# First edge layer of a four-layer graph network: reciprocal roots taken once per three groups, a ten-round pipeline, and VectorE copying the own rows out of PSUM

**Trace summary.** How to read it: one execution, slowest core, us unless ns; L and a number is a source line. 1 busy time by engine, 2 the same in 40 slices (tenths; PEclk the granted TensorE clock), 3 DMA queues, 4 the chain that set the end, 5 groups by cost and what they waited for, 6 DMA issues and landing times. The chain is left out here.

```text
span 5658.5 us, 112025 instructions
## 1 busy us (share of the span) xinstructions
PE 4264.5 (75%) x21371; PEld 2801.4 (50%) x21371; DVE 4066.6 (72%) x12862; ACT 3367.8 (60%) x8530; POOL 3466.4 (61%) x3543
## 2 busy tenths in 40 slices
PE   4776999987999979999978887888888872222222
PEld 1223777763444435666646665566656652222221
DVE  6887888888888878888868888788866652222222
ACT  4665999997999977776755555555545541111110
POOL 5762667655444425555536664766567767777777
PEclk9998999998999989999997888778889975555555
DMA  2331666654344336666646776566567762222222
GB/s 66 77 72 54 172 173 174 175 155 97 94 96 94 93 75 146 154 160 157 154 125 185 192 193 171 157 163 159 154 169 182 186 152 53 65 61 69 63 71 54
DMA packets 1179007, 716.06 MB, mean 127 GB/s; under 512 B 907478, under 2 KB 1130978, under 8 KB 1178889
## 3 DMA queue, kind: packets, MB, share of 16 engines
q1 hardware_dynamic: 1065928, 565.81, 36.7%
q0 software_dynamic: 112960, 148.99, 12.8%
HBM read 484.13 MB, written 232.61 MB: 127 GB/s over the span
## 5 line engine op out<-in xcount | busy, mean ns | idle before, releaser
L769 POOL DMA_INDIRECT xs<-t,idx x1176 | 1161.9, 988 | 817.9 <-DMA idx<-at 397.1
L1269 PE MATMUL bank<-ident,msg 128*96 128x128 f32 (+1 forms) x1568 | 305.6, 329 | 869.6 <-ACT msg L1069 777.7
L769 POOL DMA_INDIRECT xs<-c,idx x784 | 763.6, 974 | 294.1 <-issue 232.2
L1069 ACT ACTIVATE msg<-xs,now 128x96 f32<-128x96 f32 x784 | 229.1, 363 | 1081.4 <-DMA xs<-c,idx 722.0
L1269 PEld LDWEIGHTS bank<-ident,msg 128*96 128x96 f32 (+1 forms) x1568 | 216.2, 161 | 1033.0 <-ACT msg L1069 660.0
L1280 PE MATMUL bank<-w,aggT 96*128 96x96 f32 (+1 forms) x3136 | 549.9, 334 | 105.9 <-DVE aggT L1586 105.5
L769 POOL DMA_INDIRECT xd<-in_x_dram,idx x392 | 375.8, 959 | 414.3 <-DVE xn L1656 230.8
L1761 DVE SCALAR_TENSOR_TENSOR y<-bank,now,rows 128x96 f32<-128x96 f32 x392 | 97.2, 310 | 717.7 <-PE bank L1280 717.7
L1280 PEld LDWEIGHTS bank<-w,aggT 96*128 96x128 f32 (+1 forms) x3136 | 516.1, 249 | 132.6 <-issue 89.1
L1586 DVE TENSOR_TENSOR_SCAN aggT<-goes,aggT,bank 96x512 f32<-96x512 f16 (+1 forms) x392 | 495.7, 1265 | 19.4 <-PE bank L1269 19.4
L769 POOL DMA_INDIRECT got<-info_d,idx x392 | 387.6, 989 | 198.7 <-issue 113.0
(11 more groups left out here) (245 smaller groups left out, 10993.2 us busy)
## 6 DMA issues: line engine op xcount, KB each, us to landing
t<-xn SPq DMA_DIRECT2D x294, 192.0 KB
xd<-t SPq DMA_DIRECT2D x294, 192.0 KB, 3.6
goes<-goes_d SPq DMA_DIRECT2D x392, 128.0 KB
xd<-in_x_dram SPq DMA_DIRECT2D x196, 192.0 KB
t<-xo SPq DMA_DIRECT2D x196, 192.0 KB
hd<-t SPq DMA_DIRECT2D x196, 192.0 KB
hs<-t SPq DMA_DIRECT2D x196, 192.0 KB
c<-xn SPq DMA_DIRECT2D x196, 192.0 KB
```

The lines of the kernel that those rows point to most:

```text
L769: nc.gpsimd.indirect_dma_start(out=into, out_offset=None, in_=table, in_offset=bass.IndirectOffsetOnAxis(ap=indices, axis=0)).then_inc(don ...
L1269: ins = nc.tensor.transpose(bank[g.at(2)][0:m, c * P:(c + 1) * P], msg[:, g.at(2), c, 0:m], ident[:])
```

**Timings so far.**

- median of 3 runs: 5657.66 us (5653.59 to 5658.12)
- profiled execution, time / span: 5660.38 us / 5658.5 us
- granted TensorE clock, mean of the execution: 0.847 of full speed
- PE busy: 4264.5 us (75%)
- PE weight loads busy: 2801.4 us (50%)
- VectorE (DVE) busy: 4066.6 us (72%)
- ScalarE (ACT) busy: 3367.8 us (60%)
- GpSimd (POOL) busy: 3466.4 us (61%)
- tanh of the first edge layer, first and last start: 1303.9 us and 2080.7 us

**Reference program.**

```python
h = jnp.maximum(_layernorm(x, axis=-1), 0.0)
edge_input = jnp.concatenate([h[src], edge_attr], axis=-1)
messages = _gelu(edge_input @ mW1 + mb1) @ mW2 + mb2
gates = jax.nn.sigmoid(_gelu(edge_input @ gW1 + gb1) @ gW2 + gb2)
aggregated = jax.ops.segment_sum(messages * gates, dst, num_segments=x.shape[0])
combined = jnp.concatenate([h, aggregated], axis=-1)
update = _gelu(combined @ uW1 + ub1) @ uW2 + ub2
y = h + update
x = x + _standardized(y) * ln_g + ln_b      # mean and variance over the 96 features
...
```

**Modification.**

- The moments of the three kinds of rows go into a tile that holds three groups (36 columns), and `batch_roots` takes the roots of three groups at once, in every third round on VectorE; the moments of `y` join the batch that is made seven rounds after their group's own.
- The lags of the stages grow: the last compute stage moves from round 5 to round 10, and `y` gets a third buffer.
- The copy of the transposed own rows from PSUM to `hdT` moves from ScalarE to VectorE (`own_copy`), at lag 4, which is one round after TensorE's `tr_own` at lag 3, and stands before `times_gate`.
- TensorE's transposes are split into `tr_source` and `tr_own`, and the order of stages within a round changes on all engines.

```diff
--- before.py
+++ after.py
...
+Y_LAG = 7
...
         mv_d = sb("mv_d", [P, 2, 2, GT * G, 3])
         rstd_d = sb("rstd_d", [P, 2, 2, GT * G])
         nmr_d = sb("nmr_d", [P, 2, 2, GT * G])
+        mv_e = sb("mv_e", [P, 2, 3, GT * G, 3])
+        rstd_e = sb("rstd_e", [P, 2, 3, GT * G])
+        nmr_e = sb("nmr_e", [P, 2, 3, GT * G])
         mv_c = sb("mv_c", [P, 2, GT * G, 3])
         rstd_c = sb("rstd_c", [P, 2, GT * G])
...
-        y = sb("y", [P, 2, G, D])
+        y = sb("y", [P, 3, G, D])
...
@@ -656,13 +660,13 @@
                     sp.dma_start(xs[:, g.at(6), :, :], edge_view(x_src, g.j * GE)).then_inc(ph["x_in"][g.at(6)].sem, 16)
                 if ph is e0:
-                    stages = [(gather_idx(ph, plane), 0), (xs_load, 1), (edge_load, 3), (goes_load, 5), (edge_store, done)]
+                    stages = [(gather_idx(ph, plane), 0), (xs_load, 1), (edge_load, 4), (goes_load, 6), (edge_store, done)]
                 else:
                     stages = [(gather_idx(ph, plane), 0), (own_load, 1), (goes_load, 4), (edge_load, 4), (res_load, 5), (home_store, 7), (edge_store, done)]
                 pipelined(sp, EG, stages)
             sp.wait_ge(goes_out, 32)
-            edge_phase(e0, t1, 1, 11)
+            edge_phase(e0, t1, 1, 15)
             for s in range(3):
                 need(sp, e0["x_out"][s], ended(EG, 3, s))
             sp.wait_ge(rows_found, 5)
...
@@ -977,14 +971,28 @@
                     act.wait_ge(end_turned, 1)
                     nc.scalar.activation(carry[:], bank[7][0:D, 0:EG], ACT.Copy).then_inc(carried, 1)
 
+                def scaled_by(into, x, b, q, col):
+                    for c in range(G):
+                        ins = nc.scalar.activation(into[:, c, :], x[:, c, :], ACT.Identity if q == 2 else ACT.Relu,
+                                                   bias=nmr_e[:, b, q, col + c:col + c + 1],
+                                                   scale=rstd_e[:, b, q, col + c:col + c + 1])
+                    return ins
+
+                def edge_norms(g):
+                    b, col = half(g), g.c % GT * G
+                    need(act, ph["root"], ROOT * (g.use(GT) + 1))
+                    need(act, ph["tr_s"], g.j - 2)
+                    scaled_by(hs[:, g.at(3), :, 0:D], xs[:, g.at(6), :, :], b, 0, col).then_inc(ph["norm_s"].sem, 1)
+                    need(act, ph["y"], g.j - 5)
+                    need(act, ph["tr"], g.j - 5)
+                    scaled_by(hd[:, g.at(6), :, :], xd[:, g.at(6), :, :], b, 1, col).then_inc(ph["norm"].sem, 1)
+
                 def norms(g):
-                    need(act, ph["root"], (ROOT if first else ROOT + 1) * (g.j + 1))
+                    need(act, ph["root"], (ROOT + 1) * (g.j + 1))
                     need(act, ph["tr_s"], g.j - 2)
                     normed(hs[:, g.at(3), :, 0:D], xs[:, g.at(6), :, :], g.at(3), 0).then_inc(ph["norm_s"].sem, 1)
-                    if first:
-                        need(act, ph["y"], g.j - 5)
                     need(act, ph["tr"], g.j - 5)
-                    normed(hd[:, g.at(6), :, :], (xd if first else xn)[:, g.at(6), :, :], g.at(3), 1)\
+                    normed(hd[:, g.at(6), :, :], xn[:, g.at(6), :, :], g.at(3), 1)\
                         .then_inc(ph["norm"].sem, 1)
 
                 def evac_s(g):
@@ -993,11 +1001,6 @@
                     if not first:
                         need(act, ph["zh"], g.j - 1)
                     nc.scalar.activation(hsT[0:w, g.at(2), :], bank[0][0:w, :], ACT.Copy).then_inc(ph["evac_s"].sem, 1)
-
-                def evac_d(g):
-                    need(act, ph["tr"], g.j + 1)
-                    need(act, ph["z"], g.j - 5)
-                    nc.scalar.activation(hdT[0:D, g.at(6), :], bank[1][0:D, :], ACT.Copy).then_inc(ph["evac"].sem, 1)
 
                 def hidden(g):
                     if first:
@@ -1038,11 +1041,15 @@
                                          bias=bias[:, 2:3] if first else bias[:, 4:5]).then_inc(ph["g"].sem, 1)
 
                 def edge_y(g):
-                    standard(ph, g, y[:, g.at(2), :, :], 4, 2)
+                    at_roots = g.shift(Y_LAG)
+                    need(act, ph["root"], ROOT * (at_roots.use(GT) + 1))
+                    need(act, ph["yx"], g.j - 1)
+                    scaled_by(yg[:, g.at(2), :, :], y[:, g.at(3), :, :], half(at_roots), 2, at_roots.c % GT * G)\
+                        .then_inc(ph["norm_y"].sem, 1)
 
                 if first:
-                    pipelined(act, EG, [(evac_d, 1), (update_act, 3), (hidden, 1), (edge_y, 4), (half_gate, 1),
-                                        (norms, 0), (evac_s, 0)])
+                    pipelined(act, EG, [(update_act, 5), (edge_y, Y_LAG + 2), (half_gate, 4), (edge_norms, 2),
+                                        (evac_s, 2), (hidden, 3)])
                 else:
                     pipelined(act, EG, [(update_act, 5), (hidden, 3), (drop_copy, 3), (home_act, 2), (norms, 0), (evac_s, 1)])
 
...
@@ -1182,6 +1189,8 @@
                     for c in range(G):
                         ins = nc.tensor.transpose(bank[0][0:w, c * P:(c + 1) * P], hs[:, g.at(3), c, 0:w], ident[:])
                     ins.then_inc(ph["tr_s"].sem, 1)
+
+                def tr_own(g):
                     need(pe, ph["norm"], g.j + 1)
                     need(pe, ph["evac"], g.j if first else g.j - 1)
                     into = bank[1 if first else 1 + 2 * g.at(2)]
@@ -1251,8 +1260,12 @@
                                                (uw2 if first else wu2)[:], start=True, stop=True)
                     ins.then_inc(ph["u"].sem, 1)
 
+                def tr(g):
+                    tr_source(g)
+                    tr_own(g)
+
                 if first:
-                    pipelined(pe, EG, [(hid, 1), (upd_u, 3), (messages, 1), (upd_z, 2), (tr, 0)])
+                    pipelined(pe, EG, [(upd_z, 5), (messages, 4), (hid, 3), (tr_source, 2), (upd_u, 6), (tr_own, 3)])
                 else:
                     pipelined(pe, EG, [(upd_z, 5), (hid, 3), (home_z, 2), (upd_u, 5), (messages, 3),
                                        (home_u, 2), (turn_drop, 2), (tr, 1)])
...
@@ -1501,6 +1515,8 @@
                 def times(g):
                     need(dve, ph["norm_y"], g.j + 1)
                     dve.sem_inc(dve_turn, 1)
+                    if ph is e0:
+                        need(dve, ph["xr"], g.j)
                     nc.vector.tensor_tensor(yx[:], yg[:, g.at(2), :, :], wide(rows[:, 0, :]), ALU.mult)\
                         .then_inc(ph["yx"].sem, 1)
                 return times
@@ -1610,8 +1626,30 @@
                         need(dve, ph["xs"][g.at(6)], landed(g, 6, G))
                         need(dve, ph["x_in"][g.at(6)], landed(g, 6))
                     dve.sem_inc(dve_turn, 1)
+                    if first:
+                        b, col = half(g), g.c % GT * G
+                        pair_stats(xs[:, g.at(6), :, :], mv_e[:, b, 0, col:col + G, :])
+                        pair_stats(xd[:, g.at(6), :, :], mv_e[:, b, 1, col:col + G, :]).then_inc(ph["mx"].sem, 1)
+                        return
                     pair_stats(xs[:, g.at(6), :, :], mv[:, g.at(3), 0, :, :])
-                    pair_stats((xd if first else xn)[:, g.at(6), :, :], mv[:, g.at(3), 1, :, :]).then_inc(ph["mx"].sem, 1)
+                    pair_stats(xn[:, g.at(6), :, :], mv[:, g.at(3), 1, :, :]).then_inc(ph["mx"].sem, 1)
+
+                def own_copy(g):
+                    need(dve, ph["tr"], g.j + 1)
+                    need(dve, ph["z"], g.j - 5)
+                    dve.sem_inc(dve_turn, 1)
+                    nc.vector.tensor_copy(hdT[0:D, g.at(6), :], bank[1][0:D, :]).then_inc(ph["evac"].sem, 1)
+
+                def batch_roots(g):
+
+                    if g.c % GT == GT - 1:
+                        b = half(g)
+                        state = upto(g, EG, (ph["norm"], g.j - 5), (ph["norm_y"], g.j - 5 - Y_LAG), (ph["mx"], g.j + 1),
+                                     (ph["my"], g.j + 1 - Y_LAG))
+                        roots(mv_e[:, b, :, :, :].rearrange("p q c f -> p (q c) f"),
+                              scratch(3 * GT * G) + (rstd_e[:, b, :, :].rearrange("p q c -> p (q c)"),
+                                                     nmr_e[:, b, :, :].rearrange("p q c -> p (q c)")),
+                              state, ph["root"], ROOT * g.use(GT))
 
                 def spread(g):
                     need(dve, ph["tr"], g.j + 1)
@@ -1641,15 +1679,17 @@
 
                 def new_y(g):
                     need(dve, ph["u"], g.j + 1)
-                    need(dve, ph["norm_y"], g.j - 1)
+                    need(dve, ph["norm_y"], g.j - 2)
                     dve.sem_inc(dve_turn, 1)
-                    nc.vector.tensor_tensor(y[:, g.at(2), :, :], hd[:, g.at(6), :, :], tok(bank[7]), ALU.add)\
+                    nc.vector.tensor_tensor(y[:, g.at(3), :, :], hd[:, g.at(6), :, :], tok(bank[7]), ALU.add)\
```

(22 more changed lines are left out.)

**Estimate beforehand.** The prediction took a TensorE-ScalarE loop, lengthened every third round by late roots, as the bound: mean 8.4 us, +38 us over some 94 rounds, with about 12 us at the start given back, so 5695 us, range 5628 to 5722.

**Outcome.** Change in run time: +2.3%.

The change made the kernel slower: 5788.66 us against 5657.77 us before, ratio 1.0231, 95% interval [1.0213, 1.0248]. The prediction was 5695 us, with a range of 5628 to 5722 us.

A forecast was written before the change was run, and what follows sets the result against it.

The forecast's parts named there:

- Busy time alone would give rounds of 7.1 us: Edge layer: rounds would fall to about 7.1 us if only the engines' busy time counted.
- a loop holds them at 7.8 us: Plain rounds: TensorE's update product, ScalarE's steps to the source transpose (6.0 us), then 1.8 us of TensorE: 7.8 us.
- The batched roots come late in the round in which they are needed: Every third round: roots ready about 4.4 us in, ScalarE's scaling of y otherwise at 2.5; adds 1.9 us, giving 9.7.
- the second term that was too small: The 1.9 us added to every third round for late roots, making it 9.7 us.
- The mean round of 8.4 us, 0.4 us more than before: Edge layer: mean of rounds of 7.8, 7.8 and 9.7 us, 0.4 us more in some 94 rounds.
- 12 us lost at the start, as much given back while filling and draining: Waiting for three groups before the first roots costs about 12 us; lighter rounds at pipeline fill and drain return about that.
- The strongest case for faster, that VectorE runs ahead: VectorE has batched roots ready in time, all rounds 7.8 us or less, about 5634 us; faster by over 0.2%: chance 0.26.
- the prediction's +38 us for the rounds: Edge layer: 0.4 us more per round in some 94 rounds, +38 us.

**Why the prediction was wrong.**

**The main cause of the outcome.** After the change ScalarE needs, second in its round, roots that VectorE makes in that same round, in every third round and for three groups at once. They come about 2.2 us late, and the delay passes through the scaling of y, the tanh and the scaling of the source rows to TensorE, which stands 3.2 us. With ScalarE reading the roots of the batch before instead, and every instruction kept, the kernel took 5694.5 us (ratio 1.0063) where the change took 5788.7 us (1.0231): about 95 us of the 131 us lost are this wait and what hangs on it. About 60 to 66 us of those 95 are not waiting: they are TensorE running at half clock afterwards. With four products that nobody reads put into the gap, ScalarE still waited 2.24 us, the granted clock was 1.00, and the kernel took 5723.1 us (1.0126). That the two parts add up is assumed.

**Busy time alone would give rounds of 7.1 us; a loop holds them at 7.8 us.** Right. From TensorE's update product over ScalarE's gelu, scaling of y, tanh and scaling of the source rows back to TensorE's transposes, the plain round measured 7.80 us.

**The batched roots come late in the round in which they are needed.** Right in kind, too small in size. The prediction had the scaling of y start 4.4 us into the root round, the one with the batched roots, a wait of 1.9 us and a root round of 9.7 us. With the clock kept up it started at 4.85 us (1699.95 to 1704.80), waited 2.24 us, and the root round took 10.2 us. That is the second term that was too small: a mean of 8.56 us and not 8.4, about 15 us in 97 rounds. The 36-column root steps come 0.23 us apart where 12 columns had 0.20 or 0.21, and new y began 0.1 us after the start of TensorE's round, where the prediction's terms put it about 0.1 us before.

**The mean round of 8.4 us, 0.4 us more than before.** This is the step that failed: it added the wait for the roots by its length alone and took every round at full clock. TensorE had run at full clock (2.4 GHz) before the change, with idle gaps of at most 0.8 us for its transposes. After a gap of 3.2 us its pairs of 512-column products took 1.92 us where they take 1.02 us, the lower level (1.2 GHz), and this lasted into the following round: for example 11.9 us for the root round and 9.0 us for the one behind it. The mean was 9.22 us, and 8.56 us with the gap filled, so the clock is worth 0.66 us a round, or 64 us in 97 rounds. In the Trainium skill, the page "TensorE: Matmul & The Clock Gate" says in "What's actually happening" that the throttled state is the default and that activity releases it. On activity the traces agree, with 0.92 of the clock from 1400 to 2000 us against 1.00 with the added products; what the default is, no run here shows.

**VectorE's own work in the root round.** Left out of the prediction. Even with no wait of ScalarE, the root round took 9.3 us and not 7.8, because TensorE waited 1.0 us for the running sum that VectorE does last. The mean of 8.24 us is 0.44 us above the plain round of 7.8 us; against the 8.01 us before the change, 0.23 us is left, 22 us in 97 rounds. In the change itself it hides behind the longer wait.

**12 us lost at the start, as much given back while filling and draining.** The start cost 9.0 us (first tanh at 1312.9 against 1303.9 us). About 4 us came back while filling: the fifth tanh started only 5.1 us later than before (1339.8 against 1334.7 us); these 4 us are in the mean steps. Nothing was given back at the end: from the last tanh to the first copy of the next layer it took 54.6 us against 53.1.

**The strongest case for faster, that VectorE runs ahead.** It did not. Its first step in a round, new y, waits in every round for TensorE's second update product (63.9 us in 53 rounds from 1500 to 2000 us), so the roots did not start sooner.

**What was not the cause.** With the copy of the own rows back on ScalarE the kernel took 5793.1 us (1.0244 [1.0227, 1.0261]), the same. Undoing only the batching brought nothing either (5792.7 us), but other things then held the rounds up: VectorE, with roots in every round and the copy, needed 8.8 us a round and TensorE waited for it, and once in six rounds VectorE stood another 2.3 us and TensorE's clock fell. So that run decides nothing. What decides is the kernel in which ScalarE reads the older roots: the batching, the copy, the lags and the orders are all in it, and it lost 0.6% and not 2.3%. The greater part of the loss is in where the batch stands relative to its first reader.

**Parts of the sum.** Steps between tanhs, times 97: 9.22 to 8.56 us is the clock (64 us), 8.56 to 8.24 the wait at full clock (31 us), 8.24 to 8.01 the rest (22 us, VectorE's root round). With 9.0 us at the start and 1.5 us at the end this is 128 us, against the 127.9 us by which the next layer starts later. That the parts simply add is an assumption. They rest on two runs, the one with the gap filled and the one without the wait; the last part is what is left. Against the prediction's +38 us for the rounds the 97 steps took 117 us more: of the 79 us missing 64 are the clock, about 15 the root round of 10.2 us and not 9.7.

**What stays open.** How fast the layer would be with correct roots ready a round early was not tried: it needs a further round of lag between the moments and the scaling, and buffers for it. That VectorE stood 2.3 us once in a loop pass, with roots in every round, goes together with packets of instructions that only that kernel loads inside the loop (44 from 1500 to 2000 us), but that they are the reason was not tested. Moving ScalarE's scaling of y to the end of its round gave 5781.4 us (1.0230), because VectorE then waited 1.7 us in every round for the buffer of y. Moving it only behind the scaling of the rows gave 5716.9 us, still slower than before, with a clock of 0.93; which of its remaining waits (1.9 us for the roots, up to 1.9 us of VectorE for the buffer of y) pulls the clock down was not separated.

**What to carry to other kernels.**

Work that is batched over several rounds saves the mean but lengthens one round: put it ahead of its first reader by more than the batch takes (three rounds in the kernel that lost only 0.6%, whose output was not the right one), and check that round alone, not the mean, against the loop that joins the engines. Before stages are reordered, write down for each engine what its first step in a round waits for, since buffers freed by a stage that moved become new waits (1.7 us a round when the scaling of y was moved to the end). Where a wait lands on TensorE, price it twice: the longer round itself, 10.2 us and not 7.8 in every third round, which is about 0.76 us a round, and the slower clock behind it, which here cost another 0.66 us a round.

**What the runs showed of the hardware.**

- Behind a gap of 3.2 us once in three rounds TensorE, busy 84% of the time from 1400 to 2000 us, fell to half clock; with the gap filled by products that nobody reads the clock was full and the kernel 59 to 66 us faster.
- With roots in every round TensorE's longest waits were only 1.0 to 1.9 us, at 82% busy, and still the mean clock from 1400 to 2000 us was 0.95. With ScalarE's scaling of y moved behind the scaling of the rows the longest wait was 1.9 us, at 90% busy, and the clock 0.93. With ScalarE reading the roots of the batch before, TensorE was 86% busy, waited up to 1.2 us for sums, and had 1.00.
- The kernel with roots in every round loaded instructions inside the loop (44 packets from 1500 to 2000 us, none in the seven other kernels), and there VectorE stood 2.1 to 2.5 us once in six rounds.
